# Linear attention written as new step lists: input normalised on ScalarE, queries and keys split, no loops

## Chip, cores and metric

The kernel runs on 1 core of one Trainium2 chip. The metric is the device time of one execution in microseconds (us), as the median of several runs. The core has five engines, each with its own instruction stream executed in program order: TensorE (PE in the rows; its weight loads are PEld), VectorE (DVE), ScalarE (ACT), GpSimd (POOL) and SyncE (SP, which issues most DMAs). An engine waits only on semaphores.

## The reference, cut to what matters

Two transformer layers with adaptive layer norm, on an input x of 8 batches x 512 tokens x 128 features. The change touches the first half of layer 0 alone, linear attention:

```python
h = layernorm(x) * (1 + ca) + sa            # ca, sa, ga, cb, sb: rows per batch
xn = layernorm(h) * gamma + beta
q, k, v = split(xn @ Wqkv)                  # 16 heads of 8 features
q, k = elu(q) + 1, elu(k) + 1
kv = einsum('bhld,bhle->bhde', k, v)
out = einsum('bhld,bhde->bhle', q, kv) / (einsum('bhld,bhd->bhl', q, k.sum(l)) + 1e-6)
x = x + ga * (h + out @ Wout)
h2 = layernorm(x) * (1 + cb) + sb           # kept for the next phase
s = h2 @ [rt_q, rt_kv]                      # router scores, stored to DRAM
```

After it come windowed attention with a router, routed attention, a gated linear attention and a product-key expert layer. They are the same in both kernels.

## The kernel before

The program is a chain of phases with a barrier of all engines behind each. The first, `attention0_phase` (tiles named `a_`), handles one batch of 512 tokens at a time as 4 tiles of 128 tokens (TPB = 4). Its order is written by hand: each engine has a function `step(b)` in which several batches stand at different stages, and the helper `by_batch` calls it for b from -3 to 9. Steps 2, 3 and 4 are one hardware loop (`Fori`), with batch offsets in registers; the others are written out.

One batch passes these places. `measure` on VectorE takes mean and variance of a tile row (L73 and L77, ending in `var` at L79); it is used three times: on x (k = 0), on h (k = 1) and on the new x (k = 2). `power` on GpSimd turns `var` into `rstd` (L215). `negative_shift` on VectorE makes -mean * rstd (L436), which ScalarE's `normalise` (L281) uses as a bias. For k = 0 there is no shift: VectorE itself normalises x into h with four `tensor_scalar` (L85, `layer_norm_apply`, called by `scale_h`), then multiplies by 1 + ca (L447). GpSimd adds sa (`shift_h`, L220). After the second norm (L281 into `a_hn`) TensorE transposes (L338), ScalarE copies with gamma and beta (`a_hnT`, L298), TensorE projects queries (L344) and then keys and values (L346). ScalarE takes exp and relu of queries (L270, L271), then of keys (L273, L274), and copies the values (L275); VectorE joins each pair into `qf` (L453) and `kf` (L455). TensorE forms `kv` (L355), VectorE masks it to heads (L461, L462), TensorE forms numerators and denominators (L362), VectorE divides (`outputs`, L467 to L471), TensorE transposes (L383), ScalarE copies (L304), TensorE projects (L392). VectorE reads that with h added (L506, "the residual" below), GpSimd gates and adds it to X (`add`, L232 and L234). The third norm goes into `a_h2` on ScalarE (L281), GpSimd's `finish` multiplies by 1 + cb and adds sb (L225, L227; for the last two batches VectorE does it, L479 and L481), ScalarE keeps it in H (L286), and a last transpose, copy (L288), product (L387) and copy (L293) give the router scores, which SyncE stores (L205). In the rows `a_h<-X` at L281 is this third norm, since the trace drops the digit of `a_h2`.

Most tiles are single (one `hn`, `hnT`, `qf`, `kf`, `h2`), so a stage of batch b + 1 waits for the reader of batch b.

Of the kernel before, what the change touches and what calls it, by code (L numbers as in the profile page):

```python
# [8 lines left out]
ALU = mybir.AluOpType  # L9
ACT = mybir.ActivationFunctionType  # L10
AX = mybir.AxisListType
ds = bass.ds

P = 128
# [79 lines left out]
def attention0_phase(nc, ctx, m, dram):  # L94
# [4 lines left out]
    with ExitStack() as scope:  # L99
        def sb(name, shape, dt=F32):  # L100
# [29 lines left out]
                 "measure0_step measure1_step measure2_step var0_ready var1_ready var2_ready rstd0_ready rstd1_ready rstd2_ready shift1_ready shift2_ready h_step h_scaled h_ready "  # L130
                 "hn_ready hnT_ps hnT_ready q_ps kvin_ps q_act k_act v_ready feat_ready kv_ps kv_ready num_ps den_step o_ready oT_ps oT_ready attn_ps attn_read attn_gated x_ready "
# [24 lines left out]
        def by_batch(eng, step):  # L156

            for b in range(-3, 2):
                step(b)
            with eng.Fori(2, B - 3) as b:  # L160
                step(b)
            for b in range(B - 3, B + 2):
                step(b)

        def exists(b):
            return not isinstance(b, int) or 0 <= b < B

        def since(eng, signal, count):

            if not (isinstance(count, int) and count <= 0):  # L170
                eng.wait_ge(signal, count)

        def ending(b):

            return isinstance(b, int) and b >= B - 2

        with nc.Block() as block:
# [31 lines left out]
            def _(pool):  # L209
# [3 lines left out]
                def power(k, b):  # L213
                    pool.wait_ge(S[f"var{k}_ready"], b + 1)
                    nc.gpsimd.tensor_tensor(rstd[k][:, :], var[k][:, :], m["mhalf"][:, 0:TPB], ALU.pow).then_inc(S[f"rstd{k}_ready"], 1)  # L215
# [20 lines left out]
                def step(b):  # L236
                    if exists(b - 2) and not ending(b - 2):
                        finish(b - 2)
                    if exists(b + 2):
                        shift_h(b + 2)  # L240
                    if exists(b - 1):
                        power(2, b - 1)
                    if exists(b + 3):
                        power(0, b + 3)
                    if exists(b + 2):
                        since(pool, S["hn_ready"], b + 2)
                        power(1, b + 2)
                    if exists(b):
                        add(b)

                by_batch(pool, step)

            @block.scalar
            def _(act):
# [11 lines left out]
                def features(b):  # L266

                    act.wait_ge(S["q_ps"], b + 1)
                    since(act, S["feat_ready"], b)
                    nc.scalar.activation(q_exp[:, :], ps[:, 1, :], ACT.Exp)  # L270
                    nc.scalar.activation(q_pos[:, :], ps[:, 1, :], ACT.Relu).then_inc(S["q_act"], 1)  # L271
                    act.wait_ge(S["kvin_ps"], b + 1)
                    nc.scalar.activation(k_exp[:, :, :], kvin[:, :, 0:D], ACT.Exp)  # L273
                    nc.scalar.activation(k_pos[:, :, :], kvin[:, :, 0:D], ACT.Relu).then_inc(S["k_act"], 1)  # L274
                    nc.scalar.copy(v1[:, :, 0:D], kvin[:, :, D:2 * D]).then_inc(S["v_ready"], 1)  # L275

                def normalise(k, b, src, dst, ready):

                    act.wait_ge(S[f"shift{k}_ready"], b + 1)
                    for c in range(TPB):  # L280
                        ins = nc.scalar.activation(dst[:, c, :], src(c), ACT.Identity, scale=rstd[k][:, c:c + 1], bias=shift[k][:, c:c + 1])  # L281
                    ins.then_inc(S[ready], 1)

                def keep(b):
                    act.wait_ge(S["h2_ready"], b + 1)
                    nc.scalar.copy(tiles(H, b), h2[:, :, :]).then_inc(S["h2_kept"], 1)  # L286
                    act.wait_ge(S["h2T_ps"], b + 1)
                    nc.scalar.copy(h2T[:, :], ps[:, 0, :]).then_inc(S["h2T_ready"], 1)  # L288

# [5 lines left out]
                def step(b):  # L295
                    if exists(b + 1):
                        act.wait_ge(S["hnT_ps"], b + 2)
                        nc.scalar.activation(hnT[:, :], ps[:, 0, :], ACT.Identity, bias=beta[:, 0:1], scale=gamma[:, 0:1]).then_inc(S["hnT_ready"], 1)  # L298
                        features(b + 1)
                    if exists(b - 2):  # L300
                        keep(b - 2)
                    if exists(b):
                        act.wait_ge(S["oT_ps"], b + 1)
                        nc.scalar.copy(oT[:, :], ps[:, 4, :]).then_inc(S["oT_ready"], 1)  # L304
                    if exists(b - 2) and not ending(b - 2):
                        router_scores(b - 2)
                    if exists(b - 1):
                        if exists(b - 2):
                            act.wait_ge(S["h2_kept"], b - 1)
                        normalise(2, b - 1, lambda c: X[:, ds((b - 1) * TPB + c, 1), :].rearrange("p c d -> p (c d)"), h2, "h2_raw")  # L310
                    if exists(b - 2) and ending(b - 2):
                        router_scores(b - 2)
                    if exists(b + 2):

                        since(act, S["hnT_ps"], b + 2)
                        normalise(1, b + 2, lambda c: h[:, ds((b + 2) * TPB + c, 1), :].rearrange("p c d -> p (c d)"), hn, "hn_ready")

                by_batch(act, step)

            @block.tensor  # L320
            def _(pe):
# [19 lines left out]
                def project(b):  # L341

                    pe.wait_ge(S["hnT_ready"], b + 1)
                    nc.tensor.matmul(ps[:, 1, :], wqkv[:, 0:D], hnT[:, :], start=True, stop=True).then_inc(S["q_ps"], 1)  # L344
                    for c in range(TPB):
# [3 lines left out]
                def keys_values(b):  # L349

                    pe.wait_ge(S["feat_ready"], b + 1)
# [6 lines left out]
                def numerators(b):  # L358
                    pe.wait_ge(S["kv_ready"], b + 1)
                    since(pe, S["s_ready"], b - 2)  # L360
# [3 lines left out]

                def step(b):
                    if exists(b):
                        keys_values(b)
                    if exists(b + 1):
                        if exists(b - 3):
                            pe.wait_ge(S["h2T_ready"], b - 2)  # L370
                        turn(hn, b + 1, "hn_ready", "hnT_ps")
                    if exists(b):
                        numerators(b)
                    if exists(b + 1):
                        project(b + 1)
                    if exists(b - 2):
                        if exists(b):
                            pe.wait_ge(S["hnT_ready"], b + 2 if exists(b + 1) else B)
                        turn(h2, b - 2, "h2_ready", "h2T_ps")
                    if exists(b):  # L380
# [2511 lines left out]
```

## Time and profile before

| what | value |
|---|---|
| median of 3 runs | 1488.73 us (1486.9 to 1488.77) |
| the profiled execution, and its span | 1487.71 us; 1486.1 us from first to last instruction |
| the phase of the change | 0 to 148.27 us of the span |
| residual (L506) of batches 0 to 7 starts at | 41.28, 52.96, 66.76, 80.71, 94.66, 107.37, 119.24, 131.23 us |

The residual comes once per batch, so the distance between two of its starts is the length of one step. At 148.27 us SyncE issues the first DMA of the next phase, behind the barrier.

### The profile page before, as it was taken

How to read it: one execution, taken by the hardware profiler on the slowest of the kernel's cores; microseconds unless marked ns; L12 is line 12 of the kernel's file. 1: busy time of each engine (PE TensorE's matmuls, PEld its weight loads, DVE VectorE, ACT ScalarE, POOL GpSimd, SP SyncE). 2: the span in 40 equal slices, each digit the busy share in tenths (PEclk: the TensorE clock that was granted, in tenths of full speed). 3: DMA queues.
4: the chain of work that ended last, by engine and by line, in shares of the span. 5: the costliest groups of instructions: out<-in, count | busy, mean ns of one | idle time of the engine just before them, and what ended most of it. 6: DMA issues, size and time to landing. Idle time of an engine off the chain costs nothing. (4 is left out here: it accounts for less than half of the span.)

```text
span 1486.1 us, 30627 instructions
## 1 busy us (share of the span) xinstructions
PE 1262.7 (85%) x9769; PEld 925.2 (62%) x9769; DVE 1153.5 (78%) x3504; ACT 1074.3 (72%) x2380; POOL 873.6 (59%) x559
## 2 busy tenths in 40 slices
PE   4665799989998899968998889568989898989897
PEld 2542366656666677754444445347878787878787
DVE  5984677776768499843666665649999999999997
ACT  3564488877867477645666776419999999999996
POOL 2663243443334145543344443239999999999996
PEclk7997899999999999998999998869999999999999
DMA  8000100000000100014223222000000000000000
GB/s 278 1 1 1 72 2 2 2 3 2 2 30 2 33 27 30 1 35 144 72 73 91 94 85 69 18 1 3 7 5 6 4 5 4 5 4 4 5 4 8
DMA packets 32743, 45.81 MB, mean 31 GB/s; under 512 B 4916, under 2 KB 23988, under 8 KB 32248
## 3 DMA queue, kind: packets, MB, share of 16 engines
q1 hardware_dynamic: 31480, 43.98, 9.1%
q8 instruction: 61, 1.00, 0.3%
q10 hardware_dynamic: 1152, 0.41, 0.1%
q14 instruction: 50, 0.41, 0.1%
HBM read 42.04 MB, written 2.34 MB: 30 GB/s over the span
## 5 line engine op out<-in xcount | busy, mean ns | idle before, releaser
L2477 POOL TENSOR_TENSOR e_pair<-e_ex 128x1024 f32<-128x1024 f32 x256 | 479.1, 1916 | 12.4 <-ACT e_ex L2503 12.4
L2723 DVE SCALAR_TENSOR_TENSOR e_share<-e_pair,e_best,e_ps 128x1024 f32<-128x1024 f32 x256 | 321.8, 1268 | 2.6 <-ACT e_ps L2511 1.6
L2511 ACT ACTIVATE e_ps<-e_pair,e_norm 128x1024 f32<-128x1024 f32 x256 | 284.3, 1116 | 29.8 <-DVE e_share L2723 23.2
L2620 PE MATMUL e_ps<-ident,e_share 128*128 128x128 f32 x2048 | 244.4, 273 | 0.1
L811 POOL TENSOR_TENSOR b_prob<-b_prob,b_rec 128x1024 f32<-128x1024 f32 x64 | 121.1, 1893 | 204.2 <-DVE b_rec L1058 204.2
L2620 PEld LDWEIGHTS e_ps<-ident,e_share 128*128 128x128 f32 x2048 | 227.6, 141 | 1.5 <-issue 1.1
L829 ACT ACTIVATE b_prob<-b_ps,b_nmax 128x256 f32<-128x256 f32 x256 | 117.0, 466 | 7.4 <-DVE b_nmax L1047 7.3
L1859 POOL TENSOR_TENSOR d_decay<-d_grow,d_hide 128x512 f32<-128x512 f32 x64 | 83.2, 1312 | 47.1 <-DMA d_grow<-router_scores 47.1
L1047 DVE TENSOR_REDUCE b_nmax<-b_ps 128x4 f32<-128x1024 f32 x64 | 77.3, 1208 | 16.5 <-PE b_ps L974 16.2
L1903 ACT ACTIVATE d_decay<-d_decay,d_nsum 128x128 f32<-128x128 f32 x256 | 80.3, 390 | 5.0 <-POOL d_decay L1859 5.0
L933 PE MATMUL b_ps<-b_xnT,w_qkv_l_rows 128*128 128x512 f32 x128 | 69.3, 632 | 11.2 <-DVE LT L1087 3.8
L1003 PEld LDWEIGHTS b_ps<-b_probT,b_V 128*64 128x64 f32 x1024 | 55.3, 138 | 36.8 <-issue 22.8
L1937 ACT COPY d_zT<-d_ps 128x512 f32<-128x512 f32 x64 | 37.3, 585 | 55.5 <-PE d_ps L2027 55.5
L2630 PEld LDWEIGHTS e_ps<-e_wT,up_rows 128*128 128x128 f32 x512 | 63.6, 196 | 18.5 <-issue 13.9
L985 PE MATMUL b_ps<-ident,b_prob 128*128 128x128 f32 x512 | 71.6, 284 | 1.9 <-POOL b_prob L811 1.9
L2056 PE MATMUL d_ps<-d_zT,d_hT 128*128 128x512 f32 x128 | 72.9, 654 | 0.0
L1003 PE MATMUL b_ps<-b_probT,b_V 128*64 128x128 f32 x1024 | 70.7, 280 | 2.4 <-ACT b_oT L841 2.4
L1277 POOL TENSOR_TENSOR c_prob<-c_prob,c_rec 128x1024 f32<-128x1024 f32 x16 | 30.3, 1893 | 70.0 <-DVE c_rec L1620 70.0
L2027 PE MATMUL d_ps<-d_hT,d_qk 128*128 128x512 f32 x128 | 67.3, 642 | 2.3 <-ACT d_zT L1937 1.4
L985 PEld LDWEIGHTS b_ps<-ident,b_prob 128*128 128x128 f32 x512 | 56.3, 143 | 20.0 <-issue 17.2
L2630 PE MATMUL e_ps<-e_wT,up_rows 128*128 128x128 f32 x512 | 64.2, 280 | 4.1 <-ACT e_gelu L2517 2.7
L1851 POOL TENSOR_TENSOR d_rstd<-d_var,mhalf 128x4 f32<-128x4 f32 x16 | 16.2, 1010 | 74.7 <-DVE d_var L79 74.7
(384 smaller groups left out, 3006.3 us busy)
## 6 DMA issues: line engine op xcount, KB each, us to landing
d_grow<-router_scores SPq DMA_DIRECT2D x32, 512.0 KB, 4.1
r_score<-token_scores SPq DMA_DIRECT2D x8, 512.0 KB, 3.7
d_eT<-router_scores SPq DMA_DIRECT2D x64, 64.0 KB, 3.0
BC<-mod_rows SPq DMA_DIRECT2D x1, 2560.0 KB, 9.0
BC<-mod_rows SPq DMA_DIRECT2D x1, 2304.0 KB, 10.4
X<-in_x SPq DMA_DIRECT2D x8, 256.0 KB, 6.5
out<-e_y SPq DMA_DIRECT2D x32, 64.0 KB, 1.5
e_wq_rows<-in_e_wq SPq DMA_DIRECT2D x1, 1024.0 KB, 6.8
```

What stands on the lines that cost most here:

```text
L811: nc.gpsimd.tensor_tensor(prob[:, g % 2, :, :], prob[:, g % 2, :, :], rec[:, g % 2, :].unsqueeze(2).to_broadcast([P, HPG, KSPAN]), ALU.mul ...
L829: ins = nc.scalar.activation(prob[:, g % 2, hh, :], sim_bank(g)[:, hh, :], ACT.Exp, bias=nmax[:, g % 2, hh:hh + 1], accum_out=total[:, g % ...
L985: ins = nc.tensor.transpose(probT_ps[:, hh * 2 + blk, :], prob[:, g % 2, hh, blk * P:(blk + 1) * P], ident[:, :])
L1003: ins = nc.tensor.matmul(av_ps[odd * DH:(odd + 1) * DH, head // 2, :], V[:, par, c + blk, head * DH:(head + 1) * DH], probT[:, g % 2, hh * ...
L1047: dve.tensor_reduce(nmax[:, g % 2, :], sim_bank(g), AX.X, ALU.max, negate=True).then_inc(S["max_ready"], 1)
L1859: nc.gpsimd.tensor_tensor(decay[:, k % 4, :, :], grow[:, c % 2, group(hf), :], hide[:, :].unsqueeze(1).to_broadcast([P, HALF, P]), ALU.add ...
L1903: ins = nc.scalar.activation(decay[:, k % 4, hh, :], decay[:, k % 4, hh, :], ACT.Exp, bias=nsum[:, par, c * G_HEADS + head:c * G_HEADS + h ...
L2477: nc.gpsimd.tensor_tensor(pair[:, h % PAIR_SLOTS, :].rearrange("p (i j) -> p i j", j=NKEYS), ex[:, c % 2, 0, h, :].unsqueeze(2).to_broadca ...
L2511: nc.scalar.activation(scaled_ps(h), pair[:, h % PAIR_SLOTS, :], ACT.Copy, scale=norm[:, c % 2, h:h + 1]).then_inc(S["share_ready"], 1)
L2620: ins = nc.tensor.matmul(g_ps[:, e, :], share[:, h % SHARE_SLOTS, e * P:(e + 1) * P], ident[:, :], is_transpose=True, start=(h == 0 and e ...
L2630: ins = nc.tensor.matmul(up_ps, up[:, e, :], wT[:, e, :], start=(e == 0), stop=(e == EB - 1), skip_group_check=True)
L2723: dve.scalar_tensor_tensor(out=share[:, h % SHARE_SLOTS, :], in0=pair[:, h % PAIR_SLOTS, :], scalar=best[:, c % 2, h, TOPK - 1:TOPK], in1= ...
```

## The change

The phase alone changes.

1. The input norm moves from VectorE (four `tensor_scalar`, L85) to ScalarE (`input_rows`, four `activation` through `normalise`), with one `negative_shift` more on VectorE per batch. `scale_h` keeps the multiplication.
2. The queries' and the keys' features get their own functions and semaphores; on TensorE keys and values are projected ahead of the queries, with the outputs' transpose between them.
3. The second part of the masked `kv` is a `tensor_tensor` that reads the sums in PSUM and the mask in SBUF, in place of a `tensor_scalar` on the mask.
4. Each engine's `step` is a new list; `measure_x` and `power 0` run up to four batches ahead. `finish` stays on VectorE for the last batch alone.
5. No `Fori`: all steps are written out, with constants in the waits.

The core of the diff:

```diff
                 def step(b):
-                    if exists(b - 2) and not ending(b - 2):
-                        finish(b - 2)
-                    if exists(b + 2):
-                        shift_h(b + 2)
-                    if exists(b - 1):
-                        power(2, b - 1)
-                    if exists(b + 3):
-                        power(0, b + 3)
-                    if exists(b + 2):
-                        since(pool, S["hn_ready"], b + 2)
-                        power(1, b + 2)
-                    if exists(b):
-                        add(b)
-
-                by_batch(pool, step)
+                    done(b - 1, power, 2)
+                    done(b + 4, power, 0)
+                    done(b + 3, shift_h)
+                    done(b, add)
+                    if b - 1 != B - 1:
+                        done(b - 1, finish)
+                    done(b + 3, power, 1)
+
+                for b in range(-4, B + 1):
+                    step(b)
...
+                def input_rows(b):
+                    normalise(0, b, lambda c: X[:, b * TPB + c, :], lambda c: h[:, b * TPB + c, :], "h_raw")
...
+                    done(b, query_parts)
+                    done(b + 1, hidden_rows)
+                    done(b - 3, router_scores)
+                    done(b + 1, turned_hn)
+                    done(b - 2, output_rows)
+                    done(b + 3, input_rows)
+                    done(b + 1, key_parts)
+                    done(b, turned_outputs)
+                    done(b - 2, keep)
+                    done(b - 2, turned_h2)
...
+                    done(b - 2, turn_h2)
+                    done(b, project_outputs)
+                    done(b - 2, route)
+                    done(b + 1, keys_values)
+                    done(b + 2, turn_hn)
+                    done(b + 1, numerators)
+                    done(b + 2, project_pairs)
+                    done(b + 1, turn_outputs)
+                    done(b + 2, project_queries)
...
                 def scale_h(b):
 
-                    link = Chain(dve, S["h_step"], b)
-                    dve.wait_ge(S["rstd0_ready"], b + 1)
-                    link(layer_norm_apply(dve, lambda c: X[:, b * TPB + c, :], lambda c: h[:, b * TPB + c, :], mv[0], rstd[0]))
-                    if isinstance(b, int) and b == 1:
+                    dve.wait_ge(S["h_raw"], b + 1)
+                    if b == 1:
...
-                    dve.tensor_scalar(kv[:, D:], head_mask[:, D:], kv_ps[:, D:D + 1], None, ALU.mult).then_inc(S["kv_ready"], 1)
+                    dve.tensor_tensor(kv[:, D:], kv_ps[:, D:D + 1].to_broadcast([P, LIN_HEADS]), head_mask[:, D:], ALU.mult).then_inc(S["kv_ready"], 1)
...
+                    done(b, key_features)
+                    done(b + 1, negative_shift, 1)
+                    done(b + 2, scale_h)
+                    done(b + 3, negative_shift, 0)
+                    done(b - 1, residual)
+                    done(b, query_features)
+                    done(b - 2, negative_shift, 2)
+                    if b - 2 == B - 1:
                         finish(b - 2)
...
+                    done(b, keys_values)
+                    done(b + 2, measure_h)
+                    done(b, outputs)
+                    done(b - 1, measure_sum)
+                    done(b + 4, measure_x)
+                    if b < -2:
+                        modulation(b + 4)
+
+                for b in range(-4, B + 2):
+                    step(b)
```

`done(b, op)` calls `op(b)` if batch b exists; `since` leaves a wait out whose count is not positive.

ScalarE in the order of the program, before: one step behind the loop, from the copy of the transposed `hn` to the third and second norm.

```order
L298 ACTIVATE a_hnT<-a_ps,beta,gamma 128x512
L270 ACTIVATE a_q_exp<-a_ps 128x512
L271 ACTIVATE a_q_pos<-a_ps 128x512
L273 ACTIVATE a_k_exp<-a_ps 128x512
L274 ACTIVATE a_k_pos<-a_ps 128x512
L275 COPY a_v<-a_ps 128x4x128
L286 COPY H<-a_h 128x512
L288 COPY a_h2T<-a_ps 128x512
L304 COPY a_oT<-a_ps 128x512
L293 COPY a_s_row<-a_ps 2x512
L281 ACTIVATE a_h<-X,a_shift,a_rstd 128x128 x4
L281 ACTIVATE a_hn<-a_h,a_shift,a_rstd 128x128 x4
```

ScalarE now, one full step (L278 is `normalise`, and its eight rows in a run are the third norm and the input norm of another batch; L256 is `a_hnT`, L262 and L263 the queries, L269 to L272 keys and values, L305 `oT`).

```order
L262 ACTIVATE a_q_exp<-a_ps 128x512
L263 ACTIVATE a_q_pos<-a_ps 128x512
L278 ACTIVATE a_hn<-a_h,a_shift,a_rstd 128x128 x4
L310 COPY a_s_row<-a_ps 2x512
L256 ACTIVATE a_hnT<-a_ps,beta,gamma 128x512
L278 ACTIVATE a_h<-X,a_shift,a_rstd 128x128 x8
L269 ACTIVATE a_k_exp<-a_ps 128x512
L270 ACTIVATE a_k_pos<-a_ps 128x512
L272 COPY a_v<-a_ps 128x4x128
L305 COPY a_oT<-a_ps 128x512
L295 COPY H<-a_h 128x512
L300 COPY a_h2T<-a_ps 128x512
```

Four activations are added per step, two norms now stand between the copy of `hnT` and the key parts, and the query parts, which stood right behind that copy, now come at the start of the next step.

VectorE before, the first step behind the loop, from the mask of `kv`.

```order
L461 TENSOR_TENSOR a_kv<-a_ps,a_head_mask 128x128
L462 TENSOR_SCALAR a_kv<-a_head_mask,a_ps 128x16
L85 TENSOR_SCALAR a_h<-X,a_mv,a_rstd 128x128 x4
L447 TENSOR_TENSOR a_h<-a_h,BC 128x512
L71 MEMSET a_met 128x1
L73 BN_STATS a_stats<-X 128x6 x4
L75 MEMSET a_met 128x1
L77 BN_AGGR a_mv<-a_stats 128x2 x4
L79 TENSOR_SCALAR a_var<-a_mv 128x4
L467 TENSOR_SCALAR a_den<-a_ps 128x64
```

VectorE now, a full step from the key features to the mask (L481 `kf`, L462 `negative_shift`, L471 `scale_h`, L522 the residual, L476 `qf`, L488 and L489 the mask).

```order
L481 SCALAR_TENSOR_TENSOR a_kf<-a_k_exp,a_k_pos 128x512
L462 SCALAR_TENSOR_TENSOR a_shift<-a_mv,a_rstd 128x4
L471 TENSOR_TENSOR a_h<-a_h,BC 128x512
L462 SCALAR_TENSOR_TENSOR a_shift<-a_mv,a_rstd 128x4
L522 TENSOR_TENSOR a_attn<-a_ps,a_h 128x512
L476 SCALAR_TENSOR_TENSOR a_qf<-a_q_exp,a_q_pos 128x512
L462 SCALAR_TENSOR_TENSOR a_shift<-a_mv,a_rstd 128x4
L488 TENSOR_TENSOR a_kv<-a_ps,a_head_mask 128x128
L489 TENSOR_TENSOR a_kv<-a_ps,a_head_mask 128x16
```

The four rows of the input norm are gone between the mask and the multiplication, which moved ahead of the residual.

VectorE at the start of the program, now (L440 to L445 are `modulation`, for the second layer; L471 is the first batch's `scale_h`).

```order
L71 MEMSET a_met 128x1
L73 BN_STATS a_stats<-X 128x6 x4
L75 MEMSET a_met 128x1
L77 BN_AGGR a_mv<-a_stats 128x2 x4
L79 TENSOR_SCALAR a_var<-a_mv 128x4
L440 TENSOR_SCALAR a_mod<-a_mod 8x2x128
L441 TENSOR_SCALAR a_g_sign<-a_mod 8x256
L442 SCALAR_TENSOR_TENSOR a_g_abs<-a_mod 8x256
L443 TENSOR_SCALAR a_g_abs<-a_g_abs 8x256
L444 TENSOR_SCALAR a_g_sign<-a_g_sign 8x256
L445 TENSOR_TENSOR a_mod<-a_g_abs,a_g_sign 8x2x128
L471 TENSOR_TENSOR a_h<-a_h,BC 128x512
```

Before, the first batch's norm and multiplication (L85, L447) stood ahead of this measure of batch 1; now the measure and the second `modulation` stand ahead of the multiplication.

## Rows read from the trace of the kernel before

**Rows 1.** Busy time by stage: length, each engine's us (instructions), clock, DMA, GB/s.

```profile
0.00:41.28 41.28, 20.00 (x67) 12.22 (x68) 24.23 (x123) 13.81 (x27) 11.51 (x15) 0.79 0.79 250
80.71:94.66 13.95, 9.96 (x48) 7.51 (x48) 12.91 (x50) 8.79 (x19) 9.71 (x9) 0.88 0.00 0
94.66:107.37 12.71, 8.68 (x49) 6.23 (x49) 11.77 (x40) 8.46 (x18) 8.89 (x8) 1.00 0.00 0
131.23:148.27 17.04, 5.96 (x12) 1.60 (x12) 5.91 (x17) 5.68 (x12) 4.27 (x3) 0.58 0.00 0
```

**Rows 2.** Timeline of VectorE in one loop step: start, us, instruction.

```profile
82.25 0.63 DVE L462 TENSOR_SCALAR a_kv<-a_head_mask,a_ps 128x16 f32<-128x16 f32 x1
...
82.80 3.09 DVE L85 TENSOR_SCALAR a_h<-X,a_mv,a_rstd  x4
...
86.06 1.51 DVE L447 TENSOR_TENSOR a_h<-a_h,BC  x1 [0.16 <-DVE a_h L85]
...
88.81 0.35 DVE L79 TENSOR_SCALAR a_var<-a_mv 128x4 f32<-128x4 f32 x1
```

**Rows 3.** Timeline of GpSimd in the same loop step, and L455 beside it.

```profile
83.06 1.27 POOL L234 TENSOR_TENSOR X<-X,a_attn 128x512 f32 x1 [0.21 <-POOL a_attn L232]
...
85.74 1.28 POOL L227 TENSOR_TENSOR a_h<-a_h,BC 128x512 f32<-128x512 f32 x1 [0.18 <-POOL a_h L225]
...
93.62 1.39 POOL L215 TENSOR_TENSOR a_rstd<-a_var,mhalf 128x4 f32<-128x4 f32 x1 [0.46 <-DVE a_var L79]
...
94.06 0.69 DVE L455 SCALAR_TENSOR_TENSOR a_kf<-a_k_exp,a_k_pos 128x512 f32<-128x512 f32 x1
```

**Rows 4.** Timeline, VectorE: the same lines elsewhere, with GpSimd idle.

```profile
9.57 0.17 DVE L79 TENSOR_SCALAR a_var<-a_mv 128x4 f32<-128x4 f32 x1
...
14.26 0.69 DVE L447 TENSOR_TENSOR a_h<-a_h,BC 128x512 f32<-128x512 f32 x1
...
21.67 1.10 DVE L85 TENSOR_SCALAR a_h<-X,a_mv,a_rstd 128x128 f32<-128x128 f32 x4
...
32.41 0.23 DVE L462 TENSOR_SCALAR a_kv<-a_head_mask,a_ps 128x16 f32<-128x16 f32 x1
```

**Rows 5.** Timeline of ScalarE in that loop step; idle before, and releaser.

```profile
81.60 1.65 ACT L281 ACTIVATE a_hn<-a_h,a_shift,a_rstd 128x128 f32 x4 [0.17 <-DVE a_shift L436]
...
84.46 0.78 ACT L298 ACTIVATE a_hnT<-a_ps,beta,gamma 128x512 f32<-128x512 f32 x1 [1.21 <-PE a_ps L338]
...
87.30 0.60 ACT L270 ACTIVATE a_q_exp<-a_ps 128x512 f32<-128x512 f32 x1 [2.06 <-PE a_ps L344]
```

**Rows 6.** Timeline of VectorE and GpSimd after the last residual.

```profile
132.00 1.67 POOL L232 TENSOR_TENSOR a_attn<-a_attn,BC 128x512 f32<-128x512 f32 x1 [5.72 <-DVE a_attn L506]
...
132.58 1.64 DVE L481 TENSOR_TENSOR a_h<-a_h,BC 128x512 f32<-128x512 f32 x1
...
133.74 1.60 POOL L234 TENSOR_TENSOR X<-X,a_attn 128x512 f32<-128x512 f32 x1
```

**Rows 7.** Timeline of the first batch, up to its residual at L506.

```profile
15.87 0.29 DVE L73 BATCH_NORM_STATS2 a_stats<-X 128x6 f32<-128x128 f32 x1 [0.92 <-issue]
...
17.27 0.29 DVE L73 BATCH_NORM_STATS2 a_stats<-a_h 128x6 f32<-128x128 f32 x1
...
19.97 0.27 DVE L415 TENSOR_SCALAR a_mod<-a_mod 8x256 f32<-8x256 f32 x1
...
23.90 2.08 PE L344 MATMUL a_ps<-a_hnT,a_wqkv 128*128 128x512 f32 x2 [0.87 <-ACT a_hnT L298]
...
25.76 3.07 PE L346 MATMUL a_ps<-a_wqkv,a_hnT 128*128 128x256 f32 x8
...
37.77 0.60 PE L383 MATMUL a_ps<-ident,a_o 128*128 128x128 f32 x4
...
39.41 0.62 ACT L304 COPY a_oT<-a_ps 128x512 f32<-128x512 f32 x1
...
41.28 0.69 DVE L506 TENSOR_TENSOR a_attn<-a_ps,a_h 128x512 f32<-128x512 f32 x1 [0.26 <-PE a_ps L392]
```

More of the change, by code:

```diff
@@ L154, in tiles, with done @@
             return t[:, ds(b * TPB, TPB), :]
[L156 to L166, printed above, removed]
+        def done(b, op, *rest):
+            if 0 <= b < B:
+                op(b, *rest)
         def since(eng, signal, count):
-            if not (isinstance(count, int) and count <= 0):
+            if count > 0:
                 eng.wait_ge(signal, count)
-        def ending(b):
-            return isinstance(b, int) and b >= B - 2
         with nc.Block() as block:
@@ L295, in step @@
                 def step(b):
[L296 to L318, printed above, removed]
+                    done(b, query_parts)
[8 more added lines that the diff above has]
+                    done(b - 2, turned_h2)
+                for b in range(-3, B + 3):
+                    step(b)
             @block.tensor
@@ L395, in _, with turn_outputs, route @@
-                by_batch(pe, step)
+                def turn_outputs(b):
+                    pe.wait_ge(S["o_ready"], b + 1)
+                    for c in range(TPB):
+                        ins = nc.tensor.transpose(oT_ps[:, c, :], o[:, c, :], ident[:, :])
+                    ins.then_inc(S["oT_ps"], 1)
+                def route(b):
+                    pe.wait_ge(S["h2T_ready"], b + 1)
+                    pe.wait_ge(S["o_ready"], min(b + 3, B))
+                    since(pe, S["s_ready"], b)
+                    nc.tensor.matmul(s_ps, rt[:, :], h2T[:, :], start=True, stop=True).then_inc(S["s_ps"], 1)
@@ new lines, in project_outputs @@
+                def project_outputs(b):
+                    pe.wait_ge(S["oT_ready"], b + 1)
+                    since(pe, S["attn_read"], b)
+                    for c in range(TPB):
+                        ins = nc.tensor.matmul(attn_ps[:, c, :], oT[:, c * P:(c + 1) * P], wout[:, :], start=True, stop=True)
+                    ins.then_inc(S["attn_ps"], 1)
+                def step(b):
+                    done(b - 2, turn_h2)
[7 more added lines that the diff above has]
+                    done(b + 2, project_queries)
@@ L397, in _ @@
+                for b in range(-2, B + 2):
+                    step(b)
             @block.vector
@@ L424, in measure @@
                 def measure(k, b, src):
+                    since(dve, S[f"shift{k}_ready"], b)
                     link = Chain(dve, S[f"measure{k}_step"], b * MEASURE)
@@ L512, in _, with measure_h, measure_sum, residual @@
-                by_batch(dve, step)
+                def measure_h(b):
+                    dve.wait_ge(S["h_ready"], b + 1)
+                    measure(1, b, lambda c: h[:, b * TPB + c, :])
+                def measure_sum(b):
+                    dve.wait_ge(S["x_ready"], b + 1)
+                    measure(2, b, lambda c: X[:, b * TPB + c, :])
+                def residual(b):
+                    since(dve, S["x_ready"], b)
+                    dve.wait_ge(S["attn_ps"], b + 1)
+                    dve.tensor_tensor(attn[:, :, :], attn_ps, tiles(h, b), ALU.add).then_inc(S["attn_read"], 1)
@@ L515, in attention0_phase @@
+                for b in range(-4, B + 2):
+                    step(b)
         nc.clear_and_free_semaphores(list(S.values()))
```

124 lines of the change are left out of this document (54 added, 70 removed).

## The prediction

> **What bounds the kernel now.** I read the busy time by stage first, with the stages cut where one residual (L506) starts and the next one does. The phase ends at 148.27 us, and everything behind its barrier is the same code in both kernels, so the change is worth what it takes from these 148 us; no load is left that could hide it, since the DMA share is 0.79 up to 41.28 us and 0.00 in the steps behind it [rows 1]. The seven steps from 41.28 to 131.23 us take 89.95 us, 12.85 on average. In the step from 80.71, which stands for the loop's three, VectorE is busy for 12.91 of 13.95 us, GpSimd 9.71, TensorE 9.96, ScalarE 8.79 [rows 1]. VectorE sets the step.
>
> Then I looked at what VectorE does in these 12.91 us, in the timeline of the step, beside the same lines where GpSimd is idle. L85 takes 3.09 in place of 1.10, L447 1.51 in place of 0.69, L462 0.63 in place of 0.23, L79 0.35 in place of 0.17 [rows 2, 4]. The excess is 1.99 + 0.82 + 0.40 + 0.18 = 3.39 us per step. Each of the long ones lies beside a full-width `tensor_tensor` of GpSimd: L85 beside L234, L447 beside L227, behind which it ends 0.55 us later [rows 2, 3]. Behind the last residual it is to be seen from both sides: L481 on VectorE runs for 1.64, and GpSimd's L232 for 1.67, where 1.27 is its usual length [rows 3, 6]. So some VectorE operations and GpSimd's full-width ones keep each other waiting. Nothing else has this excess: L455 runs for 0.69 beside GpSimd's `power` [rows 3].
>
> **The change, part by part.**
>
> *Full step.* VectorE loses L85 and the excess: 12.91 - 3.39 - 1.10, plus 0.1 for one more shift, is 8.5, plus a new excess s. ScalarE gains four activations, 1.65 as a row of four like it [rows 5], some 1.55 up to the next row's start as an estimate: 8.79 + 1.55 = 10.34. GpSimd keeps its operations, 9.71, and TensorE its own, 9.96 at a granted clock of 0.88, or 8.68 in the step from 94.66 whose clock is 1.00 [rows 1]. So ScalarE becomes the longest, if its waits go. They are 13.95 - 8.79 = 5.16 us now; the two largest are 1.21 before L298, for TensorE's transposes, and 2.06 before L270, for the projection of the queries that the copy of `hnT` has only just released [rows 5]. In the new order the query parts come a step later and the key parts behind two norms of 1.65, so the second is covered. In front of the copy of `hnT` only the 0.57 of the router scores stand between the norm and the copy, so some 0.4 stays open, between nothing and 1.21. Full step: 10.34 + 0.4 = 10.7.
>
> *The new excess s.* Six VectorE operations can still meet GpSimd's five full-width ones: the three L79, L447, `qf` and `kf`. I put the share of a step in which GpSimd has such an operation at 5 x 1.27 / 10.7 = 0.6, and the mean loss at half an operation, 0.64: 0.38 each, 2.3 for six. VectorE is then at 10.8 in a full step, level with ScalarE, and I take 10.7 for both. The bounds are s = 0 and s = 6 x 1.27 = 7.6.
>
> `qf` and `kf` have no row beside a full-width operation; beside `power`, which touches four columns, L455 keeps its 0.69 while `power` takes 1.39 [rows 3]. The Trainium skill ("SBUF — State Buffer", section "Who interferes with whom") says that a VectorE instruction with two SBUF inputs and a GpSimd instruction that reads SBUF block each other whole, whichever comes first; the row with `power` shows no loss on VectorE, L447 and L481 agree with it. By the rule `qf` and `kf` are caught and s is 2.3, by that row alone they are not and s is four times 0.38, 1.5; the sums differ by about 1 us.
>
> *Light steps.* The input norm runs three batches ahead, so it is in four of ScalarE's steps, and in the first of these the third norm is not there yet. That leaves three full steps and four light ones. A light step on ScalarE is 8.79 + 0.4 = 9.2; on VectorE it lacks a measure, 1.4 from 15.87 to 17.27 [rows 7], 7.1 + s = 9.4. I take 9.2. Seven steps: 3 x 10.7 + 4 x 9.2 = 68.9, against 89.95: **-21.05**.
>
> *Mask.* L462 becomes a `tensor_tensor` with one operand in PSUM, as L461 beside it; its 0.40 of excess is in the sum already.
>
> *Head.* The first batch's multiplication now stands behind the measure of batch 1, which starts at 15.87 when all of x is there and takes 1.4, and behind `modulation`, from 19.97 to 21.67 or 1.7 [rows 4, 7]. It starts at 15.87 + 1.4 + 1.7 = 18.97, not at 14.26: 4.7 late. Part comes back. The measure of h waits for GpSimd's 1.27 alone; before it started at 17.27, 1.0 after that. The keys and values are projected first, where they stood 1.86 behind the queries (23.90 to 25.76). The outputs were transposed by 38.37 and copied only at 39.41, behind the key parts, 1.0 [rows 7]. 4.7 - 3.9 leaves **+1.0** for the first residual, with 0 and 4.7 as bounds.
>
> *Tail.* `finish` of batch 6 goes to GpSimd, where its 2.5 us stand ahead of the last `power`; before, it stood on VectorE and cost GpSimd 0.40 and 0.33 in L232 and L234, and the measure behind them 1.4 [rows 6]. Both ways the last `power` starts within a microsecond of the same place: **+0.5**, between -0.7 and +1.3.
>
> *No loop.* The steps behind the loop are straight code already and show no gap of their own, so I put the written-out steps at nothing, with 1 us either way. SyncE's list is unchanged, and ScalarE issues DMAs only at the start.
>
> *Sum:* -21.05 + 1.0 + 0.5 = -19.55. The profiled execution took 1487.71 us (1486.1 of span and 1.6 around it), which gives 1468.2; the median of the runs lies 1.02 above it, 1488.73, and gives **1469.2**.
>
> **The rivals.**
>
> *The collisions move and stay as large.* VectorE still needs L79, L447, `qf` and `kf`, and GpSimd is denser than before. With s = 3.39 as now, three steps of 11.9 and four of 10.5 are 77.7: -12.25 + 1.5 = -10.8, 1478. For it: the same total of GpSimd's work in a shorter step. Against it: L85, with 1.99 the largest loser, is off the engine.
>
> *ScalarE's waits stay (slower).* ScalarE executes in order, and each of its ten entries per step waits for another engine. If the 5.16 us of waits stayed, full steps would be 15.5 and light ones 13.95: 102.3 in all, +12.35 + 1.5, 1502.6. It decides when the waits w pass the point where 3 x 10.34 + 4 x 8.79 + 7w = 88.45 (89.95 less head and tail): w = 3.2. Against it: the largest wait, 2.06, was for a projection that started behind the copy right ahead of it, and that is now a step away.
>
> *No waits and no collisions (faster still).* ScalarE without gaps: 3 x 10.34 + 4 x 8.79 = 66.2, head and tail nothing: -23.75, 1465; lower if the light steps fall to VectorE's 7.1, where GpSimd, 9.71 less a `power` of 1.0, holds them at 8.7.
>
> *It changes nothing.* Steps stay near 12.6 because half of either price above is paid; nothing in the rows points to just that.
>
> **How the numbers follow.** The forecast, 1465 to 1475 on its own, has 0.73; faster still 0.09; collisions as large 0.09; no change 0.04; slower 0.05. A change of less than 0.2%, 3.0 us, cannot be told from none. The range of 1462 to 1479 takes in the first three cases and the bounds of head, tail and exposed wait, and leaves the last two out. Faster 0.91, same 0.04, slower 0.05.
>
> **What would show it.** In the new profile: residuals 10.5 to 11 us apart for batches 1 to 4 and 9 to 9.5 otherwise; the first at about 42.3 us; the next phase's first DMA near 129; ScalarE busy for over nine tenths of a full step with less than 1 us of waits; L79, `scale_h`, `qf` and `kf` longer than 0.17 and 0.69 only beside GpSimd's full-width operations, 1.5 to 2.5 us per step in all. It is wrong if full steps pass 12 us, if ScalarE waits for the key projection by more than 1 us per step, or if a later phase differs by over 1 us.

## The result, and the profile after

The changed kernel takes 1481.21 us (median of 15 runs, 1475.31 to 1487.17), the kernel before 1491.29 us in the same series (1486.9 to 1500.63). The ratio is 0.9935, with a 95% interval of 0.9921 to 0.995: 9.7 us faster, between 7.5 and 11.8. The forecast was 19.55 us and a time of 1469.2; the result lies outside its range of 1462 to 1479.

The profiled execution took 1480.87 us, with a span of 1479.3. The next phase's first DMA comes at 136.28 us where it came at 148.27, so 12.0 us are gone from the phase. The residuals (now L522) start at 43.18, 53.93, 65.12, 76.63, 86.15, 96.07, 105.83 and 115.82 us. Against the kernel before the head is 1.9 us longer (forecast 1.0), the seven steps take 72.64 us in place of 89.95 (forecast 68.9), and the tail takes 20.46 us in place of 17.04 [rows 1] (forecast 0.5 more).

Busy time by stage after, in the columns of [rows 1]: the head, the two full steps, a light step, the tail.

```profile
0.00:43.18 43.18, 18.51 (x74) 11.29 (x74) 25.70 (x127) 20.74 (x46) 14.24 (x17) 0.84 0.74 239
53.93:65.12 11.19, 8.67 (x48) 5.94 (x48) 10.66 (x48) 9.39 (x22) 9.90 (x9) 1.00 0.00 1
65.12:76.63 11.51, 8.98 (x40) 6.46 (x40) 10.67 (x48) 8.58 (x20) 10.03 (x9) 0.85 0.00 0
76.63:86.15 9.52, 8.40 (x48) 5.97 (x48) 8.39 (x36) 9.13 (x22) 7.72 (x7) 1.00 0.01 4
115.82:136.28 20.46, 7.14 (x14) 1.60 (x12) 3.71 (x16) 7.23 (x15) 6.01 (x5) 0.58 0.00 1
```

VectorE is busy for 10.66 us of a full step, which the forecast had at 10.8, and GpSimd for 9.90. Yet the two steps take 11.19 and 11.51 us and not 10.7, the second at a granted clock of 0.85. The groups of VectorE's instructions from the first to the last residual show where its time lies now (columns: line, operation, tiles, shapes, count; then busy us, mean ns; idle before).

```profile
L462 DVE SCALAR_TENSOR_TENSOR a_shift<-a_mv,a_rstd 128x4 f32<-128x4 f32 x15 | 13.0, 869 | 2.7 <-POOL a_rstd L206 2.7
L476 DVE SCALAR_TENSOR_TENSOR a_qf<-a_q_exp,a_q_pos 128x512 f32<-128x512 f32 x7 | 5.5, 788 | 0.1
L79 DVE TENSOR_SCALAR a_var<-a_mv 128x4 f32<-128x4 f32 x15 | 4.3, 285 | 0.5
L481 DVE SCALAR_TENSOR_TENSOR a_kf<-a_k_exp,a_k_pos 128x512 f32<-128x512 f32 x6 | 4.1, 688 | 0.0
L471 DVE TENSOR_TENSOR a_h<-a_h,BC 128x512 f32<-128x512 f32 x4 | 2.7, 682 | 0.0
L489 DVE TENSOR_TENSOR a_kv<-a_ps,a_head_mask 128x16 f32<-128x16 f32 x7 | 1.1, 157 | 0.0
```

L462 is `negative_shift`, on four columns. Its 13.0 us stand where 15 x 0.15 = 2.3 would do; ten of the fifteen are long, one of which starts ahead of the first residual, at 42.02. The timeline of a full step shows it beside GpSimd.

```profile
62.98 0.16 DVE L462 SCALAR_TENSOR_TENSOR a_shift<-a_mv,a_rstd 128x4 f32<-128x4 f32 x1
...
63.91 1.26 POOL L211 TENSOR_TENSOR a_h<-a_h,BC 128x512 f32<-128x512 f32 x1
63.97 1.23 DVE L462 SCALAR_TENSOR_TENSOR a_shift<-a_mv,a_rstd 128x4 f32<-128x4 f32 x1 [0.23 <-POOL a_rstd L206]
...
65.12 0.68 DVE L522 TENSOR_TENSOR a_attn<-a_ps,a_h 128x512 f32<-128x512 f32 x1
...
65.72 0.68 DVE L476 SCALAR_TENSOR_TENSOR a_qf<-a_q_exp,a_q_pos 128x512 f32<-128x512 f32 x1
...
65.88 1.64 POOL L223 TENSOR_TENSOR a_attn<-a_attn,BC 128x512 f32<-128x512 f32 x1 [0.70 <-DVE a_attn L522]
...
66.31 1.22 DVE L462 SCALAR_TENSOR_TENSOR a_shift<-a_mv,a_rstd 128x4 f32<-128x4 f32 x1
67.46 0.28 DVE L488 TENSOR_TENSOR a_kv<-a_ps,a_head_mask 128x128 f32<-128x128 f32 x1
67.59 1.27 POOL L225 TENSOR_TENSOR X<-X,a_attn 128x512 f32<-128x512 f32 x1
67.65 2.81 ACT L278 ACTIVATE a_h<-X,a_shift,a_rstd 128x128 f32<-128x128 f32 x7 [0.81 <-DVE a_shift L462]
67.66 0.16 DVE L489 TENSOR_TENSOR a_kv<-a_ps,a_head_mask 128x16 f32<-128x16 f32 x1
67.87 1.56 PE L386 MATMUL a_ps<-a_kv,a_qf 128*128 128x144 f32 x8 [1.85 <-DVE a_kv L489]
```

Of the three shifts of a step one takes 0.16. The second starts 0.06 us behind L211, the third inside L223, and both end with GpSimd's operation. Behind the third stand ScalarE's norm (a wait of 0.81 us) and the masked `kv`, for which TensorE's numerators wait 1.85 us.

The tail, with the start of the last norm (`a_h` is `h2` in these names):

```profile
121.85 1.01 POOL L206 TENSOR_TENSOR a_rstd<-a_var,mhalf 128x4 f32<-128x4 f32 x1
...
122.89 0.16 DVE L462 SCALAR_TENSOR_TENSOR a_shift<-a_mv,a_rstd 128x4 f32<-128x4 f32 x1 [2.17 <-POOL a_rstd L206]
...
123.80 1.86 PE L399 MATMUL a_ps<-a_h2T,a_rt 128*2 128x512 f32 x2 [0.68 <-ACT a_h2T L300]
125.70 0.57 ACT L310 COPY a_s_row<-a_ps 2x512 f32<-2x512 f32 x1 [1.96 <-PE a_ps L399]
126.18 1.64 ACT L278 ACTIVATE a_h<-X,a_shift,a_rstd 128x128 f32<-128x128 f32 x4
```

The shift of batch 7 ends at 123.05 us, and the norm that needs only it starts at 126.18: on ScalarE `router_scores(6)` stands ahead of it and waits for TensorE. In the kernel before, the `ending` case put the norm first.

### The profile page after: what moved, and what is told of

Read it like the earlier page. It is cut to its first block and busy times, and to the rows that moved or that the text cites. A ratio compares the mean times of both kernels' runs of the same rounds, so it can differ in the third digit from the quotient of the medians.

```text
span 1479.3 us, 30578 instructions
## 1 busy us (share of the span) xinstructions
PE 1262.4 (85%) x9769; PEld 921.3 (62%) x9769; DVE 1139.4 (77%) x3478; ACT 1084.8 (73%) x2412; POOL 879.4 (59%) x561
## 6 DMA issues: line engine op xcount, KB each, us to landing
BC<-mod_rows SPq DMA_DIRECT2D x1, 2304.0 KB, 10.1
```

## The experiments

Theory A: what the forecast missed in the steps are the shifts, blocked by GpSimd's full-width operations because they stream two inputs of SBUF; and in the tail ScalarE's order. Its main rival B: the steps are paced by the powers on GpSimd, and the long shifts only fill a wait. Apart from the edit of the kernel before, both mends together and the repeats, each experiment makes one edit in the changed kernel; "seven steps" is the time from the first to the last residual, 72.64 us there. The diffs leave out the semaphore increments.

**The shift without a second stream.**

```diff
-dve.scalar_tensor_tensor(out=shift[k][:, :], in0=mv[k][:, :, 0], scalar=-1.0, in1=rstd[k][:, :], op0=ALU.mult, op1=ALU.mult)
+for c in range(TPB):
+    ins = dve.tensor_scalar(shift[k][:, c:c + 1], mv[k][:, c, 0:1], rstd[k][:, c:c + 1], -1.0, ALU.mult, ALU.mult)
```

> The changed kernel with negative_shift written as four tensor_scalar operations on one column each, so that none of them streams two tensors. Theory A (the shift is held behind GpSimd's full-width operations because it streams two inputs of SBUF; it took 1.22 to 1.24 us there and 0.15 beside nothing): each group of four takes under 0.6 us in every step, the sum over the stage from 43.2 to 115.8 us falls from 13.0 us to under 9, the seven steps between residuals fall from 72.64 us to 64 to 68, and the next phase's first DMA comes 5 to 9 us earlier than at 136.28. Rival B (the step is set by the three powers on GpSimd, which the shifts wait for anyway): the operations get short, but the wait ahead of them grows by as much, and the phase ends within 2 us of 136.28. Rival C (the column given as scalar operand counts as a second input): each of the four is caught, nothing gets shorter, and the phase ends at 136 or later.

1471.77 us, ratio 0.9864 (0.9832 to 0.9897). The seven steps take 67.65 us and the phase ends at 131.10. The group of the shift, and two full steps by stage:

```profile
L463 DVE TENSOR_SCALAR a_shift<-a_mv,a_rstd 128x1 f32<-128x1 f32 x57 | 8.2, 203 | 1.0 <-POOL a_rstd L206 0.9
```

```profile
53.55:63.95 10.40, 8.46 (x48) 6.01 (x48) 10.10 (x56) 9.46 (x22) 9.95 (x9) 1.00 0.00 0
63.95:74.36 10.41, 8.69 (x50) 6.05 (x49) 10.11 (x57) 9.94 (x23) 9.95 (x9) 1.00 0.00 1
```

B and C are out: the idle time for the powers falls too (2.7 to 0.9 us), and no column is caught (192 to 215 ns each). VectorE is busy for 10.1 us of these steps, GpSimd for 9.95 and ScalarE for 9.5 to 9.9, and they take 10.4 us. A part of the blocking moves: L79 rises from 0.285 to 0.405 us on the mean and `qf` from 0.79 to 0.88, 2.4 us in all. Theory A stands for the steps, and 5.0 us is the difference in this profile. The same kernel again, in another series:

> The kernel with the shift in four tensor_scalar columns once more, unaltered, beside the one with both mends. Its first run gave 1471.8 us, a ratio of 0.9864 and a phase end of 131.10 us with TensorE's granted clock at 1.00 in all seven steps. If the shift is what the changed kernel lacks, the ratio stays at 0.985 to 0.989 and every step with a clock of 1.00 takes the same as there within 0.2 us; a step with a lower clock may be 0.3 to 1.1 us longer, as in the profile of both mends. If the first run was a lucky one, the ratio goes to 0.990 or more.

1475.48 us, ratio 0.9882 (0.9837 to 0.9926), phase end 132.25; the seven steps take 68.91 us, past the 64 to 68 that A had said. Six of the seven steps are within 0.02 us of the first profile; the last takes 9.49 in place of 8.21, with a granted clock of 0.82 where it had 1.00. A part of the 5.0 us is therefore this last step, which has a clock of 0.86 in the changed kernel too: TensorE is on its lower level, 1.2 GHz, in part of it. Against the second profile the difference is 3.7 us (72.64 - 68.91). The changed kernel's third step has a low clock too (0.85), and neither of these profiles has one there. The five steps at 1.00 in all three take 51.14 us in the changed kernel and 49.03 and 49.02 here. So 2.1 us are shown free of the clock; how much of the rest is the clock's was not told apart.

**Two streams, one column.** Is it the stream, or the four columns?

```diff
-    ins = dve.tensor_scalar(shift[k][:, c:c + 1], mv[k][:, c, 0:1], rstd[k][:, c:c + 1], -1.0, ALU.mult, ALU.mult)
+    ins = dve.scalar_tensor_tensor(out=shift[k][:, c:c + 1], in0=mv[k][:, c, 0:1], scalar=-1.0, in1=rstd[k][:, c:c + 1], op0=ALU.mult, op1=ALU.mult)
```

> The changed kernel with negative_shift in four scalar_tensor_tensor operations of one column each, so that each still streams two inputs of SBUF but is as narrow as in the run with four tensor_scalar operations, where the phase ended at 131.10 us and none was caught. Theory A (what is caught is the second streamed input): single columns are caught up to GpSimd's operation's end, so a group of four takes up to 1.3 us and more, the 15 groups between the residuals take 11 us or more, and the phase ends at 135 to 138. Rival D (what is caught is the four-column form, as with L79, a tensor_scalar on four columns with one input that took up to 0.97; single columns pass): groups of four stay under 0.7 us and the phase ends within 1.5 us of 131.10.

1482.93 us, ratio 0.9921 (0.9886 to 0.9956); the phase ends at 139.98. In the timeline of a full step:

```profile
67.06 1.49 DVE L463 SCALAR_TENSOR_TENSOR a_shift<-a_mv,a_rstd 128x1 f32<-128x1 f32 x4
67.11 1.28 POOL L211 TENSOR_TENSOR a_h<-a_h,BC 128x512 f32<-128x512 f32 x1
...
69.23 1.65 POOL L223 TENSOR_TENSOR a_attn<-a_attn,BC 128x512 f32<-128x512 f32 x1 [0.83 <-DVE a_attn L524]
...
69.67 1.43 DVE L463 SCALAR_TENSOR_TENSOR a_shift<-a_mv,a_rstd 128x1 f32<-128x1 f32 x4
```

One column with two streams is caught as four are; D is out. The phase ended 2 us later than A said, since the first residual, at 45.61 us, is 2.4 us late as well. The seven steps take 73.50 us.

**The mask as before.**

```diff
-dve.tensor_tensor(kv[:, D:], kv_ps[:, D:D + 1].to_broadcast([P, LIN_HEADS]), head_mask[:, D:], ALU.mult)
+dve.tensor_scalar(kv[:, D:], head_mask[:, D:], kv_ps[:, D:D + 1], None, ALU.mult)
```

> The changed kernel with the second part of the mask as tensor_scalar again (mask in SBUF, sums in PSUM as the scalar). In the changed kernel its tensor_tensor starts 0.07 us behind GpSimd's L225 and takes 0.16. If a tensor_scalar on SBUF is caught there as L462 of before was (0.63 in place of 0.23), it takes up to 1.3 us, the numerators, which wait for it, come as much later, and with them the key projection that ScalarE waits for: the seven steps grow by 2 to 6 us over 72.64. If it passes between the two operations of GpSimd: 0.23 us and no change within 1 us.

1486.53 us, ratio 0.9955 (0.9922 to 0.9988). The seven steps take 81.19 us, 8.5 more, where 2 to 6 was expected, and the phase ends at 145.35. Four of the steps have a clock of 0.75 to 0.87 and hold 7.3 us of it; the three at 1.00 in both kernels are 0.15 to 0.65 us longer each. How much the lower clock adds was not told apart, and by the intervals of their ratios the two kernels cannot be told apart in time.

```profile
L489 DVE TENSOR_SCALAR a_kv<-a_head_mask,a_ps 128x16 f32<-128x16 f32 x7 | 8.4, 1200 | 0.0
```

It is caught all seven times. So a `tensor_scalar` with one stream of 16 columns is blocked, and one of a single column is not. A scalar from PSUM, as the mask has it, is not needed for that: L79, a `tensor_scalar` of four columns that reads SBUF alone, takes 0.98 us at 45.98 in the changed kernel, beside GpSimd's L225, and 0.17 alone. The Trainium skill ("VectorE: DVE Perf Modes", section "Mode 2×_2P — use both read ports for one tensor") says that such an operation can read both halves of one tensor through two ports, if the outermost dimension that is not one is even (or odd and the same in source and destination). The Trainium skill ("SBUF — State Buffer", section "Who interferes with whom") says that this mode contends with GpSimd, that two SBUF inputs contend with a GpSimd instruction that reads SBUF, and that one input outside that mode does not. The three forms agree with it: 1.200 us for 16 columns, 1.4 and 1.5 for four pairs, 0.57 for four single columns.

**The mask alone, in the kernel before.** The same edit the other way round.

> The kernel before with only the mask's second part as tensor_tensor (sums of PSUM and mask), all else as before. In the kernel before the tensor_scalar took 0.707 us on the mean of seven and 0.23 beside nothing. If it is worth its own excess: 7 x 0.48 = 3.3 us at most, the phase ends at 145 to 147. If what it delays makes it worth as much as in the changed order, where putting it back cost 8.5 us over seven steps: the phase ends at 139 to 142. If GpSimd's operations catch other instructions in its place: the phase ends within 1 us of 148.27.

1489.42 us, ratio 0.9992 (0.9955 to 1.0028): nothing that can be told. The phase ends at 147.41, and the seven steps take 89.66 us. The groups of the mask and of `scale_h`:

```profile
L462 DVE TENSOR_TENSOR a_kv<-a_ps,a_head_mask 128x16 f32<-128x16 f32 x7 | 1.2, 165 | 0.0
L447 DVE TENSOR_TENSOR a_h<-a_h,BC x3 | 5.0, 1670 | 0.5 <-DVE a_h L85 0.5
L447 DVE TENSOR_TENSOR a_h<-a_h,BC 128x512 f32<-128x512 f32 x2 | 2.5, 1236 | 0.1
```

The mask fell from 0.71 to 0.165 us and GpSimd caught `scale_h` for longer, at 1.51 and 0.69 before [rows 2, 4]. In the loop's last step the mask loses 0.46 us, L85 gains 0.21 (3.30 for 3.09) and L447 0.24 (1.75 for 1.51). The collision moved. The same edit is worth nothing in one order and goes with 8.5 us of the steps in the other.

**The shifts first.**

```diff
+done(b - 2, negative_shift, 2)
+done(b + 3, negative_shift, 0)
 done(b + 2, scale_h)
-done(b + 3, negative_shift, 0)
 done(b - 1, residual)
 done(b, query_features)
-done(b - 2, negative_shift, 2)
```

> The changed kernel with a new order on VectorE alone: negative_shift(.,2) and then negative_shift(.,0) stand ahead of scale_h, so that they run while GpSimd is still at its powers. Theory A (held behind GpSimd's full-width operations): the shift of the third norm takes 0.15 instead of 1.22 us, that of the first too or nearly so, and the seven steps fall from 72.64 us by 3 to 8. Rival B (the step waits for the powers): scale_h, which frees GpSimd's next operation, now starts later by the wait for the powers, some 1 to 2 us a step, and the seven steps come out at 72 or above.

1477.96 us, ratio 0.9898 (0.9864 to 0.9932). The seven steps take 71.59 us, 1.05 less, and the phase ends at 134.87.

```profile
L79 DVE TENSOR_SCALAR a_var<-a_mv 128x4 f32<-128x4 f32 x15 | 7.8, 517 | 0.5
L476 DVE SCALAR_TENSOR_TENSOR a_qf<-a_q_exp,a_q_pos 128x512 f32<-128x512 f32 x7 | 7.6, 1083 | 0.1
...
L462 DVE SCALAR_TENSOR_TENSOR a_shift<-a_mv,a_rstd 128x4 f32<-128x4 f32 x15 | 2.1, 159 | 6.1 <-POOL a_rstd L206 6.0
```

Every shift is short, as A said, and the time is not back, as B said, though neither number came out (3 to 8 us less, or 72 and above): `qf` and L79 are caught in their place, and VectorE waits 6.0 us for the powers. With `scale_h` late, GpSimd waits 0.88 us before L211 in each full step. The first three steps take 10.99 us each at a clock of 1.00, with VectorE busy for only 9.93 of them: its busy time alone does not set the step.

**The input norm back on VectorE.**

```diff
-done(b + 3, negative_shift, 0)
+done(b + 3, input_rows)
...
+    ins = dve.tensor_scalar(h[:, b * TPB + c, :], X[:, b * TPB + c, :], mv[0][:, c, 0:1], rstd[0][:, c:c + 1], ALU.subtract, ALU.mult)
```

> The changed kernel with the input's norm back on VectorE (four tensor_scalar operations in the place of the first shift) and off ScalarE; the order, the leads and the split features stay. If the move of this norm is what the change gains (3.09 us off VectorE a step, 1.65 us onto ScalarE): the three full steps go from 10.75 to 11.51 us up to 12.8 to 13.8, and the phase ends 6 to 12 us later, near that of the kernel before. If the order and the leads are what gains: the full steps grow by 1 us at most, since the shift of 1.2 us goes as well, and the phase ends within 4 us of 136.28.

1483.86 us, ratio 0.9943 (0.9918 to 0.9968). The phase ends at 141.69, 5.4 us later, below the 6 to 12 of the one case and above the 4 of the other; the three steps behind the first residual take 11.57, 12.83 and 12.03 us (10.75, 11.19 and 11.51 without the edit). The norm is caught in part:

```profile
L467 DVE TENSOR_SCALAR a_h<-X,a_mv,a_rstd 128x128 f32<-128x128 f32 x13 | 6.5, 554 | 0.7 <-POOL a_rstd L206 0.7
```

So taking the move back costs a little less than half of the 12 us that the phase lost. That is not the norm alone: the edit also drops a shift that is often caught, 1.6 of the 5.4 us lie ahead of the first residual, and two steps have a clock of 0.87 and 0.71. The ratio does not tell this version from the changed kernel.

**The last norm ahead of the scores.**

```diff
-done(b - 3, router_scores)
+if b - 2 != B - 1:
+    done(b - 3, router_scores)
 done(b + 1, turned_hn)
 done(b - 2, output_rows)
+if b - 2 == B - 1:
+    done(b - 3, router_scores)
```

> The changed kernel with one swap on ScalarE: for the last batch alone, output_rows(7) stands ahead of router_scores(6). Theory A (in the changed order the last norm waits behind a copy that needs TensorE's scores, from 122.89 to 126.18 us): the norm starts within 0.4 us of its shift, the stretch from the last residual to the next phase's first DMA falls from 20.46 us to 17.0 to 17.8, and everything later moves with it, 2.7 to 3.4 us. Rival B (the norm of the last batch is not what the end waits for; the kernel's last transposes, scores and stores are): the stretch stays above 19.5 us.

1479.03 us, ratio 0.9912 (0.9879 to 0.9945). The phase ends at 133.62, and the tail takes 18.17 us, 2.3 less.

```profile
121.74 1.01 POOL L206 TENSOR_TENSOR a_rstd<-a_var,mhalf 128x4 f32<-128x4 f32 x1
...
122.78 0.16 DVE L465 SCALAR_TENSOR_TENSOR a_shift<-a_mv,a_rstd 128x4 f32<-128x4 f32 x1 [2.31 <-POOL a_rstd L206]
123.05 0.58 ACT L300 COPY a_h2T<-a_ps 128x512 f32<-128x512 f32 x1 [0.62 <-PE a_ps L348]
123.53 1.65 ACT L278 ACTIVATE a_h<-X,a_shift,a_rstd 128x128 f32<-128x128 f32 x4
```

A holds in the main, with less than it said (0.4, and 2.7 to 3.4): the norm starts 0.6 us behind its shift, with one copy in between, where it was 3.1. Of the excess over the 17.04 us of before 1.1 is left. It lies ahead of the norm too: the last `power` starts 6.29 us behind the residual, where it was 5.72, and the copy adds 0.5.

**Both mends together.**

> The changed kernel with both mends, the shift in four columns and the last norm ahead of the scores. If the two add up: seven steps of 67 to 68.5 us and a tail of 17.8 to 18.4, so the next phase's first DMA comes at 128 to 129.3 us, and the time is 19 to 22 us below the kernel before (ratio 0.985 to 0.987). If the tail's gain is lost behind the shorter steps (GpSimd's finish or SyncE's stores take over): the phase ends at 130 or later and the time is that of the four columns alone.

1472.0 us, ratio 0.9866 (0.981 to 0.9921), phase end 131.18. And once more:

> Both mends once more, unaltered, on the same chip as the run with the shift alone. The tail was 18.09 us in its first profile against 20.33 with the shift alone. If that difference reaches the end, the time is 1.5 to 3 us below the run with the shift alone; since the runs of one kernel differ by up to 12 us, an interval of the ratio that holds both is likely, and the tail itself should again be 18.0 to 18.3 us.

1472.74 us, ratio 0.9854 (0.9809 to 0.99), phase end 131.10. The tails are 18.09 and 17.88 us, the seven steps 69.74 and 69.60: 2.1 and 1.9 us over the first profile of the shift alone. In both profiles one full step has a lower clock:

```profile
54.03:65.18 11.15, 9.72 (x46) 7.05 (x47) 10.20 (x56) 9.46 (x22) 10.08 (x9) 0.85 0.00 0
65.18:75.58 10.40, 8.90 (x52) 6.26 (x51) 10.10 (x56) 9.92 (x23) 9.94 (x9) 1.00 0.00 1
```

The step at 0.85 takes 0.75 us more than the one at 1.00. Why the clock fell there in both, and in neither profile of the shift alone, stays open. The phase ends past 130 us, as the second case had it, but not for its reason: the tail's gain is there and the steps are longer. The version is faster than both kernels; that it is faster than the shift alone was not shown.

**The kernels as they were, once more.**

> The changed kernel once more, unaltered. In its first profile the gated phase took 290.2 us from d_ps's first to its last use, 4.5 more than before, and in the first three experiments 279.6 to 285.3. If that is the chip's variation from execution to execution, this profile gives another value, 279 to 288, while the changed phase ends within 0.5 us of 136.28; if the changed kernel causes it, it stays at 289 to 291.

> The kernel before once more, unaltered. In its first profile the phase ended at 148.27 us, and the gated phase took 285.7 us from d_ps's first to its last use. If the later phases vary by themselves: the gated phase takes another value between 279 and 294, while the phase of the change ends within 1 us of 148.27. If they belong to the kernel: 285.7 within 1 us.

The gated phase is the gated linear attention of a later phase, from its first to its last matmul. The changed kernel took 1481.46 us; its phase ended at 136.71, and its gated phase took 285.4 us (290.2 in the first profile). Its seven steps took 73.42 us, the second 11.86 at a clock of 0.71 and the third 12.12. The kernel before took 1491.33 us; its phase ended at 150.54, where 1 us was expected at most, for two of its late steps were longer, and its gated phase took 285.7 us again, as if it belonged to that kernel. The gated phase of the other runs took 279.6 to 293.2 us, and two profiles of one kernel differ by up to 6.9 (280.0 and 286.9 with both mends).

## Why the prediction was wrong

- *Where the change pays.* Right as to the place, the phase of the change, and VectorE's load fell. The change took 12.0 us from the phase in the first pair of profiles and 13.8 in the second.
- *The new excess s.* This step failed. It named six operations that can meet GpSimd's full-width ones, three L79, L447, `qf` and `kf`. The shifts were left out. In the changed kernel `scale_h` and `kf` never met one (0.68 and 0.69), L79 and `qf` lost 15 x 0.12 + 7 x 0.10 = 2.5 us in all, and the shifts 15 x 0.72 = 10.8. The size was near by luck, with other operations in it: 13.3 / 7 = 1.9 us a step against 2.3.
- *"I take 10.7 for both".* The second failure, and why a near total still gave a wrong time. I charged s to VectorE's own sum, level with ScalarE's 10.7. But two of the blocked operations are releases: ScalarE's norms and TensorE's numerators stand behind them. In the full steps VectorE is busy 10.66 us, near the forecast, and the steps take 11.19 and 11.51. That these waits make the difference is argued from the timeline; the second of the steps also has a clock of 0.85. With the shifts in columns the sum of the seven came out, 67.65 and 68.91 us against 68.9, but in part by luck, as its terms below did not.
- *Light steps.* I counted full and light steps by ScalarE, whose full ones are the second to the fourth. VectorE's are the first to the third: the first lacks ScalarE's third norm, but all three measures are in it. With VectorE's own 10.8 there, my numbers give four steps of 10.7 and three of 9.2, 1.5 us more. The first took 10.75 us where I had 9.2, and still 10.43 with the shift in columns, with VectorE busy for 10.22 and 10.13. The fourth, which I had at 10.7, took 9.52, and 8.69 with the shift in columns. The last three took 9.92, 9.76 and 9.99, with the shift in columns 10.03, 9.48 and 8.21, or 9.49 in the last of the second profile. In the last step ScalarE is busy for 4.5 us alone, so 9.2 was near it without a reason.
- *Full step on ScalarE.* The exposed wait before the copy of `hnT` is 0.40 us where the router scores stand ahead of it, as said, and 0.81 in the second step, where they do not yet. ScalarE's work was put too high: from one such copy to the next, 65.50 to 75.91 us with the shift in columns, it is busy for 9.94 us, where I had 10.34, and VectorE for 10.11. So ScalarE did not become the longest. For the keys it waits 1.73 us in the changed kernel's third step and 1.37 in its fifth, over the 1 us that I named as a sign of being wrong.
- *Mask.* It was put down as 0.40 of excess that goes. In the new order putting it back went with 8.5 us of the steps, and in the old one the edit gave nothing.
- *Tail.* Forecast +0.5 with 1.3 at most, measured +3.4. I followed GpSimd's side, and that was right: the last `power` starts 6.03 us behind the residual, before 5.72. What I did not follow is ScalarE's order, where `router_scores(6)` had moved ahead of the norm. The norm starts 10.36 us behind the residual, before 7.02. Undoing it gave 2.3 us of the tail.
- *Head.* +1.9 for +1.0, inside its bounds. The first `scale_h` starts at 19.10 us, where I had 18.97, so 2.9 of the 4.8 came back and not 3.9. The blocked shift is not why: the first residual is at 43.12 and 43.02 with it in columns. The rest was not taken apart.
- *The rival of collisions as large.* Its 1478 is nearer to the result than my 1469.2, but its steps, 77.7 us, are not: they took 72.64. For head and tail it had the same 1.5 us as mine.
- *Later phases.* I said that a difference of over 1 us there would count against me. From the phase's end to the end of the span the kernel before takes 1337.8 and 1338.9 us, the changed one 1343.0 and 1343.2, and with the shift in columns 1336.5 and 1343.3; over all edits of the changed kernel it is 1336.5 to 1352.6. The difference of 4 to 5 us is no larger than that between two profiles of one kernel. Whether a part belongs to the change stays open. In the first pair of profiles it leaves 6.8 of the 12.0 us (1487.71 to 1480.87); the medians differ by 10.1.

In the sum: 19.55 forecast, less 3.7 in the steps, 2.9 in the tail and 0.9 in the head, is 12.0. The steps' 3.7 holds the shifts, the light step that was full on VectorE and the low clock of two steps; what each has of it was not told apart.

## What to carry to other kernels

When VectorE and GpSimd work side by side, list every VectorE instruction with two SBUF inputs or with a `tensor_scalar` of several columns, however small, and put each against GpSimd's full-width operations in the new order; a tiny one can cost as much as a large one. Count each step by its longest engine, as a step that is light on one can be full on another. Taking one victim away helps only if the next one does not slide into its place. When an order is rewritten, look for special cases of the last iterations that it drops.

## What the runs showed of the hardware

An instruction of 0.15 us on 128 x 4 elements takes 1.23 us when it starts 0.06 us behind a GpSimd `tensor_tensor` of 1.26. The same numbers as four one-column `tensor_scalar` operations take 0.57 us there, though alone the single instruction is the shorter one. The holding goes both ways: GpSimd's L223 takes 1.64 us when it starts 0.16 us behind `qf`, which keeps its 0.68, and 1.26 in the tail, at 116.59. So an engine can be held by more than semaphores.
